# Queries and keys stacked by way of DRAM, context projections taken ahead job by job, a new order of prologue and weights, in a two-layer cross-attention kernel

### What does this kernel compute?

```python
# block 0: x (8,128,256), ctx (8,128,256), both float32
n = layer_norm(x, ln1_w, ln1_b)
q, k, v = n @ q_w + q_b, ctx @ k_w + k_b, ctx @ v_w + v_b      # 16 heads of 16
attn = softmax(where(mask1, q @ k.T / 4, lowest))
h = (attn @ v) @ cproj_w + cproj_b + x
x = h + gelu(layer_norm(h, ln2_w, ln2_b) @ fc_w + fc_b) @ proj_w + proj_b   # inner 1024
# block 1: the latents are x; keys and values of ctx and x, 256 of them per batch
q, kv = x @ q_w + q_b, concat([ctx, x], 1) @ kv_w + kv_b
attn = softmax(where(mask2 for ctx, all ones for x; q @ k.T / 16, -inf))
h = (attn @ v) @ out_w + out_b + x
out = x + gelu(rmsnorm(h, postnorm_w) @ mlp_w1 + mlp_b1) @ mlp_w2 + mlp_b2
```

### What does the change do?

- Each query or key block is written as two parts (high, low) to DRAM and read back into the stacks with three or six larger DMAs, instead of twelve small ones from SBUF. The even and odd heads of `q_stack` lie apart, with zeros that are set once, so that VectorE no longer multiplies queries by a parity column. The first job uses DMAs too, instead of copies on VectorE and ScalarE.
- Keys and values of the context are made at other times: jobs 0 and 1 in the prologue, 2 and 3 in job 0, and none in jobs 1 and 2; from job 3 on for the next job, as before. The values have three slots.
- `attend` issues shifted scores in twos and weighs in twos; the second turn of the maxima stands ahead of it. A value block has 17 columns instead of 32.
- In the prologue, keys come before queries, the memsets of two rows of `k_stack` on GpSimd are small DMAs, and four of the first twelve weight chunks are split on GpSimd instead of VectorE, in a new order of loads.

```diff
 
-def max_turn(j):
-
-    return 2 * sources(j)
+def context_ahead(j):
+
+    if j == 0:
+        return [2]
+    return [j + 1] if PAIRS - 1 <= j < JOBS - 1 else []
 
...
-    order = [("TI", 0), ("Q", 0), ("K", 0, 0), ("V", 0, 0), ("TI", 1)]
+    order = [("TI", 0), ("K", 0), ("Q", 0), ("V", 0), ("TI", 1), ("K", 1), ("V", 1)]
...
-        half = max_turn(j)
...
-        order += [("K", j + 1, 0)] if more else []
+        order += [("K", g) for g in context_ahead(j)]
         order += [("H1", j - 1, 1)] if early else []
         order += score_bursts(j, 1, 1)
-        order += [("K", j + 1, 1)] if two else []
-        order += shifted[0][:half] + [("TM", j, 1)] + shifted[0][half:] + shifted[1]
+        order += [("V", g) for g in context_ahead(j)]
+        order += [("KL", j + 1)] if two else []
+        order += [("TM", j, 1)]
+        order += shifted[0] + shifted[1]
         order += [("TO", j, 0)]
...
-        order += [("V", j + 1, 0)] if two else []
         order += [("TOT", j)]
...
+        order += [("K", 3), ("V", 3)] if j == 0 else []
...
-        order += [("V", j + 1, sources(j + 1) - 1)] if more else []
+        order += [("VL", j + 1)] if two else []
...
+    key_dram = nc.dram_tensor("key_dram", (JOBS + PAIRS, P, 2, C * T), F32)
+    query_dram = nc.dram_tensor("query_dram", (2, P, 2, C * T), F32)
+    mask_dram = nc.dram_tensor("mask_dram", (2, B * P), F32)
...
 
             def load_ctx(j):
                 if j > 0:
...
-            def stack_rows(stack, parts, done):
-
-                for r, part in enumerate(parts):
-                    for p in range(4):
-                        sp.dma_start(stack[32 * r:32 * r + 32, p].bitcast(F32), part[32 * p:32 * p + 32].bitcast(F32)).then_inc(done, 16)
+            def put_keys(*name):
+                n = key_number[name]
+                wait_drained(sp, *name)
+                src = k_parts[:, n % 2].rearrange("p h c n -> p h (c n)")
+                sp.dma_start(key_dram_of(name), src.bitcast(F32)).then_inc(keys_out[n % 2], 16)
+
+            def put_queries(j):
+                wait_drained(sp, "Q", j)
+                src = q_parts[:].rearrange("p h c n -> p h (c n)")
+                sp.dma_start(query_dram[j % 2], src.bitcast(F32)).then_inc(queries_out, 16)
+
+            def stack_keys(slot, name, done):
+
+                wait_keys_out(sp, key_number[name])
+                for r, part in enumerate((0, 0, 1)):
+                    src = key_dram_of(name)[:, part, :].rearrange("(p d) n -> d p n", d=32)
+                    dst = k_stack[32 * r:32 * r + 32, slot].rearrange("d p c n -> d p (c n)")
+                    sp.dma_start(dst.bitcast(F32), src).then_inc(done, 16)
 
             def stack_context(j):
 
-                slot = ctx_slot(j)
                 if j > 1:
                     sp.wait_ge(o_full, 2 * (j - 1))
-                wait_drained(sp, "K", j, 0)
-                if j > 0:
-                    stack_rows(k_stack[:, slot], (k_hi[:, 0], k_hi[:, 0], k_lo[:, 0]), ctx_stacked)
+                slot, done = ctx_slot(j), ctx_stacked[j % 2]
+                stack_keys(slot, ("K", j), done)
+                if j == 0:
+                    sp.wait_ge(masks_out, 16)
+                dst = k_stack[MASK_ROW:MASK_ROW + 1, slot].rearrange("o p c n -> o (p c) n")
+                first = T * (j % PAIRS)
+                src = mask_dram[layer(j):layer(j) + 1, first:first + T].rearrange("o (q n) -> o q n", q=1)
+                sp.dma_start(dst.bitcast(F32), src.to_broadcast([1, 4 * C, T])).then_inc(done, 16)
+
+            def stack_queries(j):
+
+                sp.wait_ge(queries_out, 16 * (j + 1))
+                if j > 0:
+                    sp.wait_ge(o_full, 2 * j)
                 else:
-                    for p in range(4):
-                        sp.dma_start(k_stack[64:96, slot, p].bitcast(F32), k_lo[32 * p:32 * p + 32, 0].bitcast(F32)).then_inc(ctx_stacked, 16)
-                    sp.wait_ge(masks_set, 4)
-                    sp.wait_ge(ones_set, 3)
-                for b in range(2):
-                    dst = k_stack[MASK_ROW:MASK_ROW + 1, slot, :, :, b * P:b * P + P].rearrange("o p c n -> o (p c) n")
-                    batch = 2 * (j % PAIRS) + b
-                    src = mask_bias[batch:batch + 1, layer(j):layer(j) + 1, :].bitcast(F32)
-                    sp.dma_start(dst.bitcast(F32), src.to_broadcast([1, 4 * C, P])).then_inc(ctx_stacked, 16)
-
-            def stack_queries(j):
-                sp.wait_ge(o_full, 2 * j)
-                sp.wait_ge(q_split, 4 * (j + 1))
-                stack_rows(q_stack, (q_hi, q_lo, q_hi), q_stacked)
+                    sp.wait_ge(zeros_set, 2)
+                for r, part in enumerate((0, 1, 0)):
+                    for e in range(2 if j > 0 else 1):
+                        sp.dma_start(*query_rows(j, r, part, e)).then_inc(q_stacked, 16)
 
             def stack_latents(j):
 
-                wait_drained(sp, "K", j, 1)
-                stack_rows(k_stack[:, 0], (k_hi[:, 1],), latents_stacked)
+                stack_keys(0, ("KL", j), latents_stacked)
...
-            sp.dma_start(vec[:], vectors).then_inc(consts_in, 16)
             sp.dma_start(ident_sb[:], ident).then_inc(consts_in, 16)
             load_ctx(0)
-            load_weights(0, 3)
+            load_weights(0, 2)
+            sp.dma_start(vec[:], vectors).then_inc(consts_in, 16)
+            load_weights(2, 3)
             sp.dma_start(mask1_sb[:], mask1).then_inc(masks_in, 16)
             sp.dma_start(mask2_sb, mask2).then_inc(masks_in, 16)
             sp.dma_start(mask1_all, mask1.rearrange("b n -> (b n)").partition_broadcast(P)).then_inc(masks_in, 16)
+            load_ctx(1)
+            load_x(1)
+            put_masks()
+            put_keys("K", 0)
+            put_queries(0)
+            stack_context(0)
+            stack_queries(0)
+            load_weights(3, 6)
+            put_keys("K", 1)
+            load_ctx(2)
+            stack_context(1)
             sp.dma_start(bias_rows[:], rows.rearrange("r n -> (r n)").partition_broadcast(P)).then_inc(biases_in, 16)
-            load_x(1)
-            load_ctx(1)
-            load_weights(3, 3 + W_RING)
-            stack_context(0)
...
-                if j + 2 < JOBS:
+                if 0 < j < PAIRS - 1:
+                    stack_context(j + 1)
+                if j + 1 < JOBS:
+                    put_queries(j + 1)
+                for g in context_ahead(j):
+                    put_keys("K", g)
+                if PAIRS - 1 <= j < JOBS - 1:
+                    stack_context(j + 1)
+                if j + 1 < JOBS and layer(j + 1) == 1:
+                    put_keys("KL", j + 1)
+                if j == 0:
+                    load_ctx(3)
+                    load_weights(6, 10)
...
                     load_ctx(j + 2)
-                if j + 1 < JOBS:
-                    stack_context(j + 1)
-                if j == 0:
-                    load_weights(3 + W_RING, FIRST_L1)
-                if j == PAIRS + 1:
-                    load_weights(FIRST_L1_MLP + W_RING, len(CHUNK_SLOT))
...
+                if j == 0:
+                    load_weights(10, L0_LOADS)
+                    put_keys("K", 3)
+                    load_ctx(4)
...
-                            at = (2 * k + e) * n * P
-                            mm = pe.matmul(bank[:, at:at + n * P], q_stack[rows_, p, e, c, cols],
+                    for e in range(2):
+                        for k, p in enumerate(pairs):
+                            at = (len(pairs) * e + k) * n * P
+                            mm = pe.matmul(bank[:, at:at + n * P], q_stack[rows_, e, p, c, cols],
                                            k_stack[rows_, slots, p, c, cols], start=True, stop=True)
                     mm.then_inc(full, 1)
...
                     for h in range(4):
-                        mm = pe.matmul(o_bank[32 * h:32 * h + 32, quad * P:quad * P + P],
-                                       v_ones[:, b, s, 4 * quad + h, :], probs[:, slot, h * P:h * P + P],
-                                       start=s == 0, stop=s == n - 1)
+                        head = 4 * quad + h
+                        v = v_lat[:, b, head, :] if s else v_ctx[:, j % V_SLOTS, b, head, :]
+                        mm = pe.matmul(o_bank[32 * h:32 * h + HD + 1, quad * P:quad * P + P],
+                                       v, probs[:, slot, h * P:h * P + P], start=s == 0, stop=s == n - 1)
                     if i == QUADS * n - 1:
...
                 last = QUADS * n
-                for i in range(last + LAG):
-                    if b == 0 and i == max_turn(j):
-                        turn_max(j, 1)
-                        if j > 1 and (n == 1 or j + 1 < JOBS):
-                            mlp_down(j - 2, 2 if n == 1 else 3)
-                    if i < last:
-                        shifted(i)
-                    if b == 1 and i == LAG - 1 and j > 1 and n == 1:
+                for i in range(0, last, 2):
```

(205 more changed lines are left out.)

290 lines of the change are left out of this document (131 added, 159 removed).

### What does the profiler show before the change?

One profiled execution on the slowest core, in us unless ns is written; L12 is line 12 of the kernel. 1 busy time (PEld: TensorE's weight loads), 2 busy tenths in 40 slices (PEclk: granted clock), 3 DMA queues, 4 the chain that ended last, 5 costly groups with the idle time before them and its releaser, 6 DMA issues.

```text
span 332.6 us, 7002 instructions
## 1 busy us (share of the span) xinstructions
PE 281.6 (85%) x2640; PEld 250.8 (75%) x2640; DVE 225.2 (68%) x425; ACT 186.3 (56%) x355; POOL 111.5 (34%) x135
## 2 busy tenths in 40 slices
PE   0170973698989999999999999999999999999695
PEld 0070941695889889989986998769987799768584
DVE  4989596748647947765894459995798159734632
ACT  3049372436657856773857638786557733683231
POOL 6703020215025624640442404596442402310200
PEclk9997696759999999999999999999999999999999
DMA  6265126612473359258212651238203381000000
GB/s 208 80 212 142 52 61 187 137 32 51 98 168 133 82 117 259 75 125 218 57 36 63 170 118 34 65 99 230 56 1 94 75 218 33 3 33 2 2 32 32
DMA packets 18432, 32.33 MB, mean 97 GB/s; under 512 B 4824, under 2 KB 7520, under 8 KB 18400
## 3 DMA queue, kind: packets, MB, share of 16 engines
q1 hardware_dynamic: 16672, 29.14, 33.6%
q0 software_dynamic: 1728, 2.76, 3.2%
HBM read 10.19 MB, written 1.05 MB: 34 GB/s over the span
## 4 chain that ended last, share of the span: by engine, by line
PE 54%; DVE 18%; issue 8%; ACT 8%; SPq 6%; DMA 4%; POOL 2%; ACTq 0%; DVEq 0%; POOLq 0%
PE bank L379 22%; PE mlp_bank L379 10%; PE o_bank L503 7%; PE bank L469 6%; DVE neg_max L927 5%; PE bank L489 5%; SPq L288 4%; PE bank L416 3%; DVE x_norm L877 3%; ACT probs L731 2%; DVE w_lo L851 1%; PE bank L528 1%; DVE k_lo L913 1%; DMA q_stack<-q_hi 1%; DMA ident_sb<-ident 1%
## 5 line engine op out<-in xcount | busy, mean ns | idle before, releaser
L927 DVE TENSOR_REDUCE neg_max<-bank 128x2 f32<-128x512 f32 (+1 forms) x96 | 60.4, 683 | 16.4 <-PE bank L469 15.8
L751 ACT ACTIVATE gelu_raw<-bank,vec 128x256 f32<-128x256 f32 x64 | 27.0, 473 | 56.4 <-PE bank L379 55.9
L469 PE MATMUL bank<-k_stack,q_stack 97*128 97x128 f32 (+1 forms) x256 | 39.0, 300 | 9.4 <-DMA k_stack<-mask_bias 7.8
L469 PEld LDWEIGHTS bank<-k_stack,q_stack 97*128 97x128 f32 x256 | 35.2, 209 | 10.6 <-DVE q_stack L1024 8.0
L379 PE MATMUL mlp_bank<-w_hi,hid_hi 128*128 128x256 f32 x128 | 37.6, 294 | 3.1 <-DVE hid_lo L995 3.1
L489 PE MATMUL bank<-q_stack,k_stack 98*128 98x256 f32 x192 | 37.4, 307 | 1.8 <-DVE k_lo L913 1.0
L379 PE MATMUL bank<-y_hi,w_hi 128*128 128x256 f32 x128 | 37.4, 292 | 1.4 <-DVE y_lo L891 1.4
L731 ACT ACTIVATE probs<-bank 128x512 f32<-128x512 f32 x64 | 34.6, 613 | 6.1 <-PE bank L489 5.7
L503 PE MATMUL o_bank<-probs,v_ones 128*32 128x128 f32 x768 | 34.9, 282 | 2.8 <-ACT probs L731 2.0
L379 PE MATMUL bank<-y_hi,w_lo 128*128 128x256 f32 x128 | 36.2, 282 | 0.0
L379 PE MATMUL bank<-y_lo,w_hi 128*128 128x256 f32 x128 | 36.2, 282 | 0.0
(11 more groups left out here) (115 smaller groups left out, 723.9 us busy)
## 6 DMA issues: line engine op xcount, KB each, us to landing
q_stack<-q_hi SPq DMA_DIRECT2D x56, 128.0 KB, 3.3
w_raw<-weights SPq DMA_DIRECT2D x24, 256.0 KB, 3.9
k_stack<-k_hi SPq DMA_DIRECT2D x72, 64.0 KB, 2.3
q_stack<-q_lo SPq DMA_DIRECT2D x28, 128.0 KB, 3.5
ctx_raw<-ctxT SPq DMA_DIRECT2D x8, 256.0 KB, 2.8
k_stack<-k_lo SPq DMA_DIRECT2D x32, 64.0 KB
x_sb<-x SPq DMA_DIRECT2D x4, 256.0 KB, 3.0
k_stack<-k_hi POOLq DMA_DIRECT2D x16, 64.0 KB, 2.5
```

The source lines that it names most:

```text
L469: mm = pe.matmul(bank[:, at:at + n * P], q_stack[rows_, p, e, c, cols], k_stack[rows_, slots, p, c, cols], start=True, stop=True)
L751: nc.scalar.activation(gelu_raw[:, i % 2, f, :], bank[:, f * T:f * T + T], ACT.Gelu_apprx_tanh, bias=col(layer(j), V_FCB, 2 * i + f)).then ...
L927: nc.vector.tensor_reduce(neg_max[:, b, first:first + 2 * heads - 1:2], bank[:].rearrange("p (h n) -> p h n", h=heads), AX.X, ALU.max, neg ...
```

### How long did it take before?

| | before |
|---|---|
| median of three runs | 333.41 us |
| the profiled execution, its own time | 334.6 us |
| span in its profile | 332.6 us |
| TensorE busy | 281.6 us (85%) |
| VectorE busy | 225.2 us (68%) |
| ScalarE busy | 186.3 us (56%) |
| GpSimd busy | 111.5 us (34%) |
| chain that ended last, by engine | PE 54%, DVE 18%, issue 8%, ACT 8%, SPq 6%, DMA 4% |

### What was predicted before the run?

The prediction took TensorE to bound the kernel from about 75 us on, so the gain had to come from its 35 idle microseconds before. Sum: 333.4 - 7.5 - 6 - 5 - 2 = 313 us, 8 in 10 between 299 and 326.

### Faster or slower?

New time over old: 1.0483, so slower.

The changed kernel takes 346.53 us (median of four, 346.02 to 350.91) against 333.37 before: ratio 1.0483, interval 1.0409 to 1.0557. It is 13.2 us slower where 20 us faster was forecast. Now and then a kernel has a slower execution at a lower clock: the ratios and their intervals leave these out, the medians beside them do not.

What follows compares the result with a forecast made beforehand.

Steps and rivals of the forecast that it cites:

- The fills of the key stack's rows cost the prologue about 6.5 us: Prologue: first scaling of x takes 7.28 us beside GpSimd's fills, later 0.74; fills become DMAs, so about 6.5 us go.
- Two passes through DRAM replace the copies: Prologue: job 0's stack copies go, two DRAM passes replace them, 1 us more gained; first scores from 32.77 to near 25.
- Job 0 gains 6 us: Job 0: VectorE sets the pace and loses splits of weights and masking of queries; minus 6 us.
- Keys and values of jobs 2 and 3 leave the nearly full jobs 1 and 2: Jobs 1 and 2: context work fills idle TensorE time in prologue and job 0; minus 5 us, partly from clock.
- A better filled scoring stage: Later jobs: with fewer switches in the attention, it may give 0.3 us in a job, some 2 us.
- The strongest way to the other side: Late GpSimd splits and round trips, maxima turn short of filler: 2 to 3 us lost in each of eight jobs, 338 us.
- Slower by over 1%: Whole kernel: the outcome of a time over 1% above the kernel before, given a chance of 0.05.

### Why was the prediction wrong?

**The main cause.** The way of keys and queries through DRAM, and the work that stands in order around it, took back the gain of the prologue and of job 0 and lengthened job 3. Two edits of the changed kernel show it, and neither touches what is computed or the passes themselves. The first only reorders three queues: loads of one context and three weight chunks go ahead of a wait for keys, roundings of weights and of a context change places on ScalarE, and one square root on GpSimd goes ahead of its wait for queries. With it the kernel took 343.6 us instead of 346.5. The second is one wait that keeps the big transfers of job 3 behind the 8 KB of the maxima: 342.9. With both it took 339.5, which is 7.1 of the 13.2 us. Putting back the order of the attention alone (350.2 us) or the timing of the context alone (351.0) gave nothing.

In the profiled executions the forecast failed most in job 0. Up to the first scores it gained 3.6 us where 7.5 were forecast; job 0 lost 7.0 where 6 were to be gained; jobs 1 and 2 lost 1.5 together where 5 were to be gained; and all behind them, with 2 to be gained, lost 11.4, of which job 3 is 6.6 and job 7 is 3.7.

- *The fills of the key stack's rows cost the prologue about 6.5 us.* Right, as far as two traces show it. The operation that took 7.28 us beside GpSimd's memset is no longer held, and the first inputs are turned at 7.19 us instead of 14.77, then waiting for a load. The Trainium skill, "SBUF — State Buffer", section "SBUF: two separate sides", has VectorE operations of some kinds and GpSimd operations take turns on one shared pair of ports under an exclusive lock, the loser blocked for the whole instruction. The trace before agrees: the two instructions in those 7.28 us took 5.39 and 1.97 us beside fills of 5.21 and 1.83, and the same two took 0.74 us together later.
- *Two passes through DRAM replace the copies, and the first scores gain 1 us more than the fills give.* This is the step that failed first: the passes were priced at 1 us less than the copies. From the last low half to the first score it took 6.3 us before and 13.7 after, 7.4 us more. The sum left out that 768 KB for keys and 768 KB for queries have to be read back behind the two writes. With no bulk loads beside them the scores still started at 28.8 us, with the DMA engines full at 139 to 184 GB/s. So the first scores came 3.6 us earlier than before, not 7.5.
- *Job 0 gains 6 us, since VectorE sets its pace and loses work.* This is the step that failed by most. VectorE lost 4.5 us of work there and the job gained nothing: from its first scores to its end it took 37.8 us instead of 30.8. In the changed kernel VectorE's work did not set the pace. VectorE waited 5.67 us for a context whose load SyncE had issued behind a wait for keys, and TensorE waited 3.3 us for exponentials that ScalarE began only behind weights loaded the same way. And TensorE was busy for 29.2 us of the job at a mean clock of 0.61, against 22.9 at 0.73 before. A row of busy time says what an engine does, not what it waits for once its neighbours' queues are reordered.
- *Keys and values of jobs 2 and 3 leave the nearly full jobs 1 and 2, 5 us with part of it from a clock that falls less.* The clock went the other way: 66 us at half clock instead of 27 (52 to 56 in the three other executions). With bursts taken out, TensorE waited 2.4 us ahead of the second turn of the maxima in each of these jobs, and in that wait or soon behind it the granted clock fell to 0.50 for about 7 us. The Trainium skill, "TensorE: Matmul & The Clock Gate", section "HAM oscillation — how this bites in real kernels", describes waits that send the clock to half again and again; the trace agrees in kind. But clock and loss are not the same: with transposes filling that wait the clock rose to 0.941 and the kernel took 348.1 us. And the move itself did not lose the time: with the context timing put back, jobs 1 and 2 took 66.9 us, against 64.0 to 66.1 in the profiles with the new timing (62.9 before the change), and the kernel took 4.4 us more. Something else in these jobs ate more than the move gave; what, is open.
- *A better filled scoring stage gives 2 us in the later jobs.* Jobs 4 to 6 took 0.3 to 0.4 us more each; TensorE waits 0.9 to 1.3 us in each of them for VectorE, which now drains the bank of the queries where ScalarE did. That this wait is the cause was not tried. The new order of the attention, done alone in the kernel before, cost 3.7 us by the ratio of 1.0111. Job 3 is another matter, told below.
- *The strongest way to the other side was round trips and splits that arrive late, in every job, 338 us.* The right mechanism in half its words, and still 8.5 us short. The round trips hurt where something short waits next to them, the prologue, job 0 and job 3, and not in each of eight jobs; TensorE waited only 0.6 us for splits on GpSimd; and a turn of the maxima with too little filler gave 10.6 us of waits, whose removal alone gave no time. Slower by over 1% had a chance of 0.05 and deserved far more.

**Job 3.** The reads of the next keys were issued 1.1 us ahead of the small DMA that the second half of the attention needs; that DMA took 5.4 us instead of 2.9 before the change. The Trainium skill, "DMA: Bandwidth & Descriptors", section "Issuing engines are not separate DMA queues", says that transfers from different issuing engines run on the same 16 DMA engines and interleave; the trace agrees, as this one was issued by GpSimd and the reads by SyncE. With the reads, and the write and the load behind them, held until it had landed, the job took 32.6 us instead of 38.0. In jobs 4 to 6 the same reads stand beside the same small DMA, which takes 4.6 to 5.1 us, and cost nothing visible: the first half of the attention is twice as long there, and TensorE has no wait for it.

**What stays open.** 5.5 us above the kernel before are left with both edits. In the profiles the stretch to the end of job 0 is then 1.3 us shorter than before (13.5 were forecast); jobs 1, 2 and 3 are 0.9, 1.9 and 1.2 longer in spite of four bursts fewer in jobs 1 and 2, jobs 4 to 6 together 1.1, job 7 1.2. That VectorE's low half of the queries stands ahead of the maxima is not the reason (338.8 us with it moved). In job 0 both 8 KB DMAs of the maxima still take 5.2 and 4.8 us (1.7 and 2.0 before the change), and TensorE waits 2.2 us for the second; no run frees them. The intervals are 2 to 6 us wide to either side, and a run of one kernel can differ by 4 us from the next, so the split between the two edits (2.9 and 3.7) is rough. Their sum is better founded: with both the interval ends at 1.0384, below the 1.0409 where that of the changed kernel begins. And the passes through DRAM were never taken out, only what stands around them; that they cost the prologue 7.4 us is read from the two traces. That ScalarE and VectorE were held in job 0 is shown by the first edit only as one group, not one by one.

### What carries over to other kernels?

When a change replaces copies by passes through DRAM, price the bytes and both completions, and then walk each in-order queue: whatever is issued behind the new wait (a load, a rounding, a small square root) now arrives as late as that wait. Keep big transfers that are not urgent behind the small one that is; one wait for it can make the kernel faster. And work taken out of a job is worth its full time only where its engine sets the pace there; here four bursts fewer gave 1 to 3 us in jobs 1 and 2 together, and left TensorE a wait of 2.4 us in each.

### What did the runs show of the hardware?

- An 8 KB DMA issued 1.1 us behind 768 KB of reads on another queue, with 768 KB more issued about 1 us behind it, landed in 5.4 us. With all of these held back it landed in 2.3 us, beside no big transfer in 1.7.
- Reads of 256 and 128 KB in runs of 2 KB from DRAM into the stacks kept the 16 DMA engines at shares of 1.06 to 1.08 while moving only 139 to 184 GB/s.
- Two scalings on VectorE took 5.39 and 1.97 us beside memsets of 5.21 and 1.83 us on GpSimd, and 0.74 us together without them.
- In jobs 1 and 2 a wait of TensorE of about 2.4 us went with 6 to 7 us at the half clock, which ended 6 and 9 us behind it; the kernel before had 27 us at half clock in all, all of it in its first 75 us. The same code of job 7 had 6.8 us at half clock in one profiled execution and none in another, and took 37.2 and 34.7 us.
